# A mixture-of-experts kernel: the residual row joins each expert's output ahead of its weight

**Trace summary.** The page is one execution under the profiler, slowest core; times in us unless marked ns, Lnnn a source line. Parts: engine busy times, 40 slices in busy tenths (PEclk is TensorE's granted clock), DMA queues, the critical chain, the costliest instruction groups (busy, mean ns, idle before and its releaser), DMA issues. The chain is left out here.

```text
span 530.3 us, 13020 instructions
## 1 busy us (share of the span) xinstructions
PE 465.2 (88%) x2860; PEld 343.3 (65%) x2861; DVE 400.7 (76%) x1311; ACT 362.0 (68%) x957; POOL 296.9 (56%) x289
## 2 busy tenths in 40 slices
PE   5798888888888887759999999999999999992991
PEld 2244444444444443459999999999999999891430
DVE  0999999999999999977777666666666555551795
ACT  3688888888888888564666555665566656452487
POOL 0004777777777777767755565555655564442121
PEclk9999999999999999898999999999999999997897
DMA  5455656666445444133432222222222222114895
GB/s 200 158 159 185 199 199 201 201 199 199 160 160 166 162 142 131 51 93 117 122 100 73 79 76 81 73 72 80 75 69 77 77 67 64 47 56 144 283 369 160
DMA packets 53848, 70.60 MB, mean 133 GB/s; under 512 B 8346, under 2 KB 32029, under 8 KB 53808
## 3 DMA queue, kind: packets, MB, share of 16 engines
q1 hardware_dynamic: 45392, 53.17, 32.2%
q0 software_dynamic: 8416, 16.99, 9.8%
HBM read 43.56 MB, written 27.03 MB: 133 GB/s over the span
## 5 line engine op out<-in xcount | busy, mean ns | idle before, releaser
L470 POOL DMA_INDIRECT expert_rows<-yres,slot x128 | 151.5, 1183 | 94.5 <-issue 80.8
L488 POOL DMA_INDIRECT expert_out<-yo,fdst x135 | 137.2, 1017 | 97.5 <-ACT yo L675 70.1
L898 PE MATMUL ps<-w2s,kv 128*128 x1080 | 136.0, 278 | 0.2
L898 PEld LDWEIGHTS ps<-w2s,kv 128*128 128x128 f32 x1080 | 128.7, 193 | 1.6 <-issue 0.3
L675 ACT ACTIVATE yo<-ps,fw 128x128 f32<-128x128 f32 x135 | 43.4, 364 | 85.1 <-PE ps L898 38.0
L883 PE MATMUL ps<-xb,state_r 128*128 128x256 f32 x672 | 93.5, 289 | 4.4 <-issue 3.5
L662 ACT ACTIVATE kv<-ps 128x512 f32<-128x512 f32 (+1 forms) x158 | 84.7, 538 | 13.9 <-PE ps L879 4.3
L883 PEld LDWEIGHTS ps<-xb,state_r 128*128 128x128 f32 x672 | 83.2, 189 | 6.8 <-issue 4.6
L736 PE MATMUL ps<-xs,wx 128*128 128x512 f32 x160 | 78.7, 607 | 5.5 <-DMA wx<-projections 4.1
L984 DVE TENSOR_TENSOR_SCAN state<-dec,kv 128x512 f32<-128x512 f32 x64 | 74.7, 1207 | 0.0
L772 PE MATMUL ps<-state,others_c 128*128 128x512 f32 x128 | 66.1, 622 | 5.3 <-DVE state L994 3.7
(11 more groups left out here) (136 smaller groups left out, 675.2 us busy)
## 6 DMA issues: line engine op xcount, KB each, us to landing
kv<-values SPq DMA_DIRECT2D x64, 256.0 KB, 3.4
xl<-expert_rows SPq DMA_DIRECT2D x56, 131.0 KB, 2.1
xs<-x SPq DMA_DIRECT2D x16, 256.0 KB, 4.6
values<-vs SPq DMA_DIRECT2D x16, 256.0 KB, 2.0
state<-expert_out SPq DMA_DIRECT2D x16, 256.0 KB, 4.6
w1s<-expert_out SPq DMA_DIRECT2D x16, 256.0 KB, 5.1
out<-yres SPq DMA_DIRECT2D x16, 256.0 KB, 3.3
expert_out<-yo,fdst POOLq DMA_INDIRECT x135
```

The source lines that it names most:

```text
L470: pool.indirect_dma_start(out=rows, out_offset=bass.IndirectOffsetOnAxis(ap=slot[:, s % 2, m:m + 1], axis=0), in_=yres[:, s * TL + t, :], ...
L488: pool.indirect_dma_start(out=ybuf, out_offset=bass.IndirectOffsetOnAxis(ap=fdst[:, s.of(RB), t:t + 1], axis=0), in_=yo[:, s.of(RB), t, :] ...
L898: mm = nc.tensor.matmul(ps[:, 5 + s.par, t * P:(t + 1) * P], hb[:, s.par, f, t * P:(t + 1) * P], w2s[:, bass.ds(e, 1), f, :].rearrange("p ...
```

**Old kernel.**

| | us |
|---|---|
| median of three runs | 534.63 (533.94 to 538.74) |
| profiled execution, its time and span | 532.11, 530.3 |
| TensorE busy | 465.2 (88%) |
| VectorE busy | 400.7 (76%) |
| ScalarE busy | 362.0 (68%) |
| L1182, VectorE, PSUM less SBUF, 128x256, mean of one | 0.425 |
| L1177, VectorE, copy from PSUM, 128x128, mean of one (280 to 460 us) | 0.291 |
| load of a half tile's rows, issue to landing, median (435 to 470 us) | 1.9 |

**Reference program.**

```python
x = layernorm(x + attention(x))                 # 8192 tokens of 128
logits = x @ gate_w.T                           # 8 experts
w, sel = top_k(logits, 2); w = softmax(w)
h = silu(einsum('td,edf->tef', x, w1))          # F = 512
y = einsum('tef,efd->ted', h, w2)
out = sum over the two chosen e of  w[t,e] * y[t,e]
x = layernorm(x + out)
```

**Change tried.**

`add_rows` adds the tile's rows to the expert's output in a new buffer `yx` before `weigh` multiplies; a slot of the ring is free when that is done. In the last stage TensorE sums the two results in PSUM and, except in the first and last group, VectorE's statistics and ScalarE's four applies read PSUM directly; GpSimd applies nothing there. Eight matmuls run ahead of the sums. VectorE copies a tile's weights before it splits its rows, and a few early steps trade places.

```diff
@@ sync, load_rows
                 wait(sp, bx_ps, s.n - RB + 1)
-                wait(sp, field_read, s.n - RB + 1)
+                wait(sp, yx_sb, s.n - RB + 1)
@@ scalar, weigh
-                act.wait_ge(yo_ps, s.n + 1)
+                act.wait_ge(yx_sb, s.n + 1)
...
-                    nc.scalar.activation(yo[:, s.of(RB), t, :], ps[:, 5 + s.par, t * D:(t + 1) * D], ACT.Copy,
+                    nc.scalar.activation(yo[:, s.of(RB), t, :], yx[:, s.par, t, :], ACT.Copy,
@@ scalar, final_apply
-                for t in range(CG - 1):
...
+                for t in range(CG if s < GROUPS - 1 else LAST_ACT):
+                    nc.scalar.activation(yres[:, s * CG + t, 0:D], summed(s, t), ACT.Identity,
+                                         bias=csh[:, s % 2, t:t + 1], scale=crs[:, s % 2, t:t + 1]).then_inc(co_sb, 1)
@@ tensor, outputs
-                wait(pe, yo_sb, upto(s, k, -1))
+                wait(pe, yx_sb, s.n - 1)
@@ tensor, early steps
             turn_rows(Step(0, 2, RB), 2)
+            pe.wait_ge(y_sb, UNITS * TL)
+            outputs(Step(0, 1, RB), 1)
@@ tensor, last stage
-                wait(pe, yr_sb, s - 3)
+                wait(pe, co_sb, (s - 3) * CG)
...
-            for s in range(1, GROUPS):
+            for _ in range(8):
+                nc.tensor.matmul(ps[:, 4, :], idn, wx[:, 0:4, :].rearrange("p w d -> p (w d)"), start=True, stop=True)
+            for s in range(1, GROUPS - 1):
                 add_up(s)
@@ vector, expert stage
+            def add_rows(s, k):
+
+                if not has(k, 0, TILES):
+                    return
+                n = row_blocks(s, k)
+                dve.wait_ge(yo_ps, s.n + 1)
+                wait(dve, yo_sb, upto(s, k, -1))
+                v.tensor_tensor(yx[:, s.par, 0:n], ps[:, 5 + s.par, 0:n * D].rearrange("p (t d) -> p t d", d=D),
+                                xl[:, s.of(RB), 0:n, 0:D], ALU.add).then_inc(yx_sb, 1)
+
             def bodyb(s, k):
                 kn = None if k is None else k + 1
+                if k is None or k > 1:
+                    copy_weights(s + 1, kn)
                 if k != 0:
                     split_rows(s + 1, kn)
-                    copy_weights(s + 1, kn)
                 fields(s, k)
-                late_table(k)
+                add_rows(s - 1, None if k is None else k - 1)
+                if k is not None:
+                    late_table(k - 1)
@@ vector, last stage
-                    v.tensor_tensor(group, ps[:, s % 4, :].rearrange("p (t d) -> p t d", d=D), group, ALU.add).then_inc(yr_sb, 1)
...
-                    v.bn_stats(cs6[:, t, :], yres[:, s * CG + t, 0:D]).then_inc(cchain, 1)
+                    v.bn_stats(cs6[:, t, :], summed(s, t)).then_inc(cchain, 1)
...
+            for t in range(LAST_ACT, CG):
+                row = yres[:, last * CG + t, 0:D]
+                v.tensor_scalar(row, row, crs[:, last % 2, t:t + 1], csh[:, last % 2, t:t + 1], ALU.mult, ALU.add
+                                ).then_inc(cl_sb, 1)
```

More of the change, by code:

```diff
@@ L64 @@
 RC = 8
+LAST_ACT = 2
 class Step:
@@ L265, in build @@
         yo = sb("yo", [P, RB, ST, D])
+        yx = sb("yx", [P, 2, ST, D])
         fsel = sb("fsel", [P, ST])
@@ L316, in build @@
         h_ps, h_sb, yo_ps, yo_sb = (sem(s) for s in ("h_ps", "h_sb", "yo_ps", "yo_sb"))
+        yx_sb = sem("yx_sb")
         fth_sb, fchain, field_read = sem("fth_sb"), sem("fchain"), sem("field_read")
@@ L337, in turned_bank, with summed @@
             return ps[:, 3 - k if k in (0, 1) else 4 + 3 * s.par, :]
+        def summed(s, t):
+            if s in (0, GROUPS - 1):
+                return yres[:, s * CG + t, 0:D]
+            return ps[:, s % 4, t * D:(t + 1) * D]
         def settle(eng):
@@ L435, in store @@
             def store(s):
-                sp.wait_ge(co_sb, (s + 1) * (CG - 1))
-                sp.wait_ge(cl_sb, s + 1)
+                if s == GROUPS - 1:
+                    sp.wait_ge(cl_sb, CG - LAST_ACT)
+                    sp.wait_ge(co_sb, s * CG + LAST_ACT)
+                else:
+                    sp.wait_ge(co_sb, (s + 1) * CG)
                 sp.dma_start(out[:, s * CG:(s + 1) * CG, :], yres[:, s * CG:(s + 1) * CG, 0:D]).then_inc(stored, 16)
@@ L492, in _ @@
             tiles(pool, 0, 2 * RB, give_back)
[L494 to L498, removed]
         @block.scalar
@@ L697, in bodyb @@
                 weigh(s - 2, None if k is None else k - 2)
+                if k == 1:
+                    silu(s, k)
                 lead_rows(s + 1, None if k is None else k + 1)
-                silu(s, k)
+                if k != 1:
+                    silu(s, k)
                 if k == 0:
@@ L709, in final_root @@
                     act.wait_ge(cchain, (s + 1) * (2 * CG))
-                    wait(act, cl_sb, s - 1)
+                    wait(act, csh_sb, s - 1)
                     root(cmv[:, s % 2, :, 1], cln[:], crs[:, s % 2], eps[:], cln_sb, crs_sb, s)
@@ L716, in final_apply @@
                 act.wait_ge(csh_sb, s + 1)
-                for t in range(CG - 1):
-                    row = yres[:, s * CG + t, 0:D]
-                    nc.scalar.activation(row, row, ACT.Identity, bias=csh[:, s % 2, t:t + 1],
-                                         scale=crs[:, s % 2, t:t + 1]).then_inc(co_sb, 1)
+                for t in range(CG if s < GROUPS - 1 else LAST_ACT):
+                    nc.scalar.activation(yres[:, s * CG + t, 0:D], summed(s, t), ACT.Identity,
+                                         bias=csh[:, s % 2, t:t + 1], scale=crs[:, s % 2, t:t + 1]).then_inc(co_sb, 1)
             for s in range(GROUPS + 1):
@@ L924, in _ @@
             turn_rows(Step(0, 2, RB), 2)
+            pe.wait_ge(y_sb, UNITS * TL)
+            outputs(Step(0, 1, RB), 1)
             def bodyb(s, k):
                 k1, kn = (None,) * 2 if k is None else (k - 1, k + 1)
-                if k == 2:
-                    pe.wait_ge(y_sb, UNITS * TL)
                 if k == RB - 1:
@@ L937, in bodyb @@
                     pe.wait_ge(table_sb, 8)
-                outputs(s - 1, k1)
+                if k != 2:
+                    outputs(s - 1, k1)
             steps(pe, 2, RB, FULL - 1, FULL + RB - 1 - (FULL - 1) % RB - 1, RB, bodyb)
@@ L945, in add_up @@
                 pe.wait_ge(y_in[s % RC], (s // RC + 1) * 32)
-                wait(pe, yr_sb, s - 3)
-                nc.tensor.matmul(bank, idn, y0[:, s % RC].rearrange("p t d -> p (t d)"), start=True, stop=False)
-                nc.tensor.matmul(bank, idn, y1[:, s % RC].rearrange("p t d -> p (t d)"), start=False, stop=True
+                wait(pe, co_sb, (s - 3) * CG)
+                nc.tensor.matmul(bank, idn, y1[:, s % RC].rearrange("p t d -> p (t d)"), start=True, stop=False)
+                nc.tensor.matmul(bank, idn, y0[:, s % RC].rearrange("p t d -> p (t d)"), start=False, stop=True
                                  ).then_inc(ya_ps, 1)
-            for s in range(1, GROUPS):
+            for _ in range(8):
+                nc.tensor.matmul(ps[:, 4, :], idn, wx[:, 0:4, :].rearrange("p w d -> p (w d)"), start=True, stop=True)
+            for s in range(1, GROUPS - 1):
                 add_up(s)
@@ L1286, in _ @@
             mask_sums(last, UNITS - 1)
+            copy_weights(Step(0, 2, RB), 2)
             dve.wait_ge(cnt_ps, 1)
@@ L1357, in fields @@
                                        ).then_inc(field_read, 1)
+            def add_rows(s, k):
[6 more added lines that the diff above has]
+                                xl[:, s.of(RB), 0:n, 0:D], ALU.add).then_inc(yx_sb, 1)
             def bodyb(s, k):
                 kn = None if k is None else k + 1
+                if k is None or k > 1:
+                    copy_weights(s + 1, kn)
                 if k != 0:
                     split_rows(s + 1, kn)
-                    copy_weights(s + 1, kn)
                 fields(s, k)
-                late_table(k)
+                add_rows(s - 1, None if k is None else k - 1)
+                if k is not None:
+                    late_table(k - 1)
             tiles(dve, 0, 5 * RB, bodyb)
             def final_add(s):
[L1370 to L1379, removed]
-                    v.tensor_tensor(group, ps[:, s % 4, :].rearrange("p (t d) -> p t d", d=D), group, ALU.add).then_inc(yr_sb, 1)
+                dve.wait_ge(y_in[s % RC], (s // RC + 1) * 32)
+                n, group = 1 if s == 0 else 2, yres[:, s * CG:(s + 1) * CG, 0:D]
+                v.tensor_tensor(group, y0[:, s % RC], y1[:, s % RC], ALU.add).then_inc(yr_sb, 1)
+                dve.wait_ge(yr_sb, n)
             def final_stats(s):
-                if not 0 <= s < GROUPS:
-                    return
-                dve.wait_ge(yr_sb, s + 1)
+                wait(dve, ya_ps, min(s, GROUPS - 2))
                 wait(dve, cchain, s * (2 * CG))
@@ L1400, in final_shift @@
             def final_shift(s):
-                if not 0 <= s < GROUPS:
-                    return
                 dve.wait_ge(crs_sb, s + 1)
```

(21 more changed lines are left out.)

**Forecast.** The prediction took TensorE to set the expert stage's pace before, and late row loads, through a two-tile loop, after the change: 534.6 + 15 (expert stage) - 8 (last stage) = 541.5 us; predicted 541, range 530 to 549.

**Outcome.** Change in run time: +4.8%.

The kernel became slower: 561.33 us (median of four runs, 560.56 to 562.23) against 535.5 before (now four runs, 533.94 to 538.74), a ratio of 1.048 (95% interval 1.044 to 1.052), or 25.8 us more.

What follows compares the result with a forecast made beforehand.

Steps and rivals of the forecast that it cites:

- a loop over two tiles: Expert stage: row load waits for the new add; period (3.7 + 3.4) / 2 = 3.58 us whole tile, 2.7 half tile.
- TensorE's term of the loop: Expert stage: TensorE's time for one step, put at 3.4 us for a whole tile and 2.0 us for a half tile.
- a landing of 2.1 or 1.9 us: Expert stage: time for a row load's data to arrive after its issue, 2.1 us whole tile, 1.9 us half tile.
- 1.0 us to the issue: Expert stage: time counted before the row load's DMA is issued, taken from the old path after the field read, about 1.0 us.
- 4 + 11 = 15 us: Expert stage: time lost to late row loads, 4 us over some 48 whole tiles and 11 us over 20 half tiles.
- the last stage's gain: Last stage: about 8 us saved in all by its new arrangement.
- a shorter group: Last stage: without VectorE's residual add, a group falls from 1.91 to about 1.7 us; 15 x 0.2 = 3 us saved.
- an earlier start: Last stage: TensorE's dummy matmuls let the first group start 2 us earlier.
- the split last group: Last stage: splitting the final group saves 1 us.
- reads of PSUM: Last stage: reading from PSUM directly saves perhaps 1 to 2 us.
- the forecast's 1.7 us a group: Last stage: ScalarE, with four rows to apply, sets the time of a group at about 1.7 us.
- the side forecast as likeliest: Whole kernel: slower by over 1%, chance 0.55; within 1% had 0.25, faster by over 1% had 0.2.

**Why the direction was right and the size was not.**

**The main cause is the row load that starts late.** The change made a slot of the four-tile row ring free only after the new add, and so every row load starts after the output matmuls of a tile, with one TensorE step left before its rows are needed. That closes a loop: the turn of a tile, the matmuls of the same step, the add that follows them, the load into the slot that the add freed, and the turn of the tile two further on. From a load's issue to its turn it was 5.44 us before (364.33 to 369.77) and 2.12 after (380.63 to 382.75), about the 2.1 us of a landing. With the add reading a constant buffer in place of the rows (the residual is left out), so that loads again start once the fields are read, the changed kernel took 534.9 us in place of 561.3, 0.9987 of the time before (0.9956 to 1.0019). With a late start alone put into the kernel before (a load waits until ScalarE has weighted the tile that held its slot), that kernel took 568.1 in place of 536.1. So the add, the new order of VectorE's work and the new last stage together change nothing that can be measured, though not nothing one by one: in the profile of the constant-buffer kernel, from the seventh to the twenty-third tile the whole tiles took 2.9 us longer than before, and from there to the first half tile 2.9 us less.

**Right: which wait it would be.** The forecast was that the load, and not VectorE's extra work, sets the pace, through a loop over two tiles. In the profile after, the weight loads of TensorE's turns wait for rows 30 times, 20.6 us in all, where the trace before has a single wait of 0.4 us. Moving SyncE's read of the row number ahead of the wait for the add took 0.64 us out of the loop and 0.31 out of each half tile, which is what a loop over two tiles gives, and the time fell from 561.3 to 543.8 us.

**Wrong: TensorE's term of the loop.** The sum put 3.4 us (whole tile) and 2.0 us (half tile) for TensorE's part, about the least time from one turn to the next in steady flow. In the loop it is longer. A step among whole tiles of the kernel before:

```profile
376.62 0.38 PE L732 MATMUL ps<-setup_c,xl 128*128 128x128 f32 x2
376.76 1.66 PE L883 MATMUL ps<-xb,state_r 128*128 128x256 f32 x12
378.25 1.95 PE L898 MATMUL ps<-w2s,kv 128*128 x16
```

The same step in the kernel after, with the add that waits for its end:

```profile
375.45 0.44 PE L741 MATMUL ps<-setup_c,xl 128*128 128x128 f32 x2
375.75 1.67 PE L892 MATMUL ps<-xb,state_r 128*128 128x256 f32 x12
377.26 1.95 PE L907 MATMUL ps<-w2s,kv 128*128 x16
...
379.34 0.42 DVE L1379 TENSOR_TENSOR yx<-ps,xl 128x256 f32<-128x256 f32 x1 [0.46 <-PE ps L907]
```

Before, the next turn starts at 380.04, 3.42 us after the first and ahead of the second matmuls' end (380.20). In the loop, the first matmuls start 0.30 us after the turn in place of 0.14, and the add starts 0.13 us after the second matmuls have ended, so that their overlap with the next turn no longer helps: from the turn's start to the add's start it is 3.89 us (375.45 to 379.34), and 2.67 us for a half tile (487.65 to 490.32). The forecast had 0.1 us or so for signals elsewhere in its sum; its other terms, a landing of 2.1 or 1.9 us and 1.0 us to the issue, were about right or a little high. With the measured terms the loop gives (3.89 + 0.42 + 0.87 + 2.12) / 2 = 3.65 us and (2.67 + 0.30 + 0.88 + 2.05) / 2 = 2.95 us, where 3.58 and 2.7 were forecast and 3.71 and 2.95 measured. In place of 4 + 11 = 15 us the two kinds of tile cost 10.9 + 16.1 = 27 us. The forecast also had slips of arithmetic: its own terms give (3.7 + 3.4) / 2 = 3.55 and not 3.58, and 20 half tiles at 2.7 in place of its 2.1 are 12 us and not 11; put right, they leave its sum within 1 us.

**Missed: late landings have no slack left.** Two of the whole tiles took 5.48 and 4.72 us because their rows landed late, about 3 of the 10.9 us. The chain shows one (start, us, what):

```profile
411.92 0.43 DVE yx L1379
...
413.23 4.00 DMA xl<-expert_rows
417.24 0.04 issue
417.28 0.44 PE ps L741 x2
```

Over 400 to 510 us the landing took 1.7 / 1.8 / 4.0 us (least, median, most), so the median is no safe size for a loop without slack. In the kernel before, a landing of 2.9 us between 400 and 490 us cost TensorE no wait for rows that the profile shows.

**Wrong: the last stage's gain.** About 8 us were forecast (3 from a shorter group, 2 from an earlier start, 1 from the split last group, 1 to 2 from reads of PSUM; only the first of these was worked out from the profile). From the last scatter's issue to the end it was 49.1 us before and 45.3 after, 3.8 less. The first statistics of a PSUM group come 11.3 us after that scatter in place of 15.0, which is 3.7 of it; a group takes 1.90 in place of 1.96 us; the tail from the last PSUM group's statistics is 0.7 us longer. So the start gave more than forecast, the group 0.06 us and not 0.2, and the tail, where the split last group was to save 1 us, got longer. VectorE's 0.66 us of add left the path, but ScalarE applies four rows in 1.49 us where it applied three in 1.25, and has two small steps besides (0.30 and 0.21), which the forecast's 1.7 us a group left out. Reading PSUM was faster (0.37 us a row against 0.42), not fast enough to pay for the fourth row. TensorE's sums follow ScalarE through the four banks and take 1.72 us a group by themselves (505.51 to 507.23 us before), so a group could not get far below the 1.8 to 2.1 us that most groups now take. The DMA engines, at a share of 0.86 from 496 to 522 us before, are at 0.99 from 526 to 552 us after; whether they would hold back a shorter group is not shown. All this is read from timelines; no run varied the last stage alone. The other profiles bear it out in part: the constant-buffer kernel, with the same new last stage, also takes 1.90 us a group, but starts its first PSUM group 13.0 us after its last scatter and needs 47.0 us from there to the end, and the old kernel with late loads takes 1.96 and starts at 16.5. So the start differs by 1.5 us or so between profiles that share a last stage.

Put together: forecast +15 - 8 = +7 us to 541; measured, from the turn of the first tile to the end, +28.7 - 3.65 = +25 us, beside 25.8 in the medians. Slower was the side forecast as likeliest, with 0.55, and for the right reason; the loop sized about 12 us too short and the last stage's gain some 4 us too large put the range of 530 to 549 us too low.

**What to carry to other kernels.**

When an operation reads a ring's buffer later than anything did before, follow the slot: from that read's end through the wait, the address read, the issue and the landing to the next use, and count over how many steps the loop closes. Its period is the sum divided by those steps, with each engine's time taken as it is when the pipeline has run dry and not as its share in steady flow; a deeper ring, or a copy that frees the slot early, is the thing to weigh against it. Where a stage is full on TensorE, compare instructions per stretch, since its busy share stayed at 100% among the whole tiles here (350 to 400 us) while they became 6% longer.

**What the runs showed of the hardware that was not expected.**

- SyncE needs 0.88 us from the end of the add to the DMA's issue when it reads a row number from memory on the way, and 0.24 us when the number was read before the wait.
- A row load of 65.5 KB landed in 1.8 us and one of 131 KB in 2.1 (medians). The Trainium skill, "DMA: Bandwidth & Descriptors", section "Anatomy of one DMA — SWDGE (gpsimd) path", gives about 2.0 us of fixed cost and then a term that grows with the bytes, for the GpSimd path. These loads are SyncE's and came in slightly below it, and the small difference between the two sizes agrees with a cost that is mostly fixed. The rare landing of 4.0 us is in the trace without a cause that it shows.
- One program (the changed kernel with a constant buffer in the add) took 532.5 to 539.1 us over ten runs, and the expert stage began 3 us apart in two profiles with the same attention code. Differences under 1% between single executions of this kernel mean little.
